# Two adapter layers on 8 cores: the first product takes raw x and gets the adapter's part added, loads in mixed order, third weight sum by accumulating DMAs

### What is the reference?

```python
def adapter0(x, A, B, ids):                       # rank 16, scaling 1
    z0 = einsum('bni,bri->bnr', x, B[ids])
    return einsum('bnr,bor->bno', z0, A[ids])

def linear_adapter1(x, weight, bias, A, B, scale, ids):
    base = einsum('bsi,oi->bso', x, weight) + bias
    low = einsum('bsi,bri->bsr', x, A[ids])
    return base + scale[ids][:, None, None] * einsum('bsr,bor->bso', low, B[ids])

x = x + adapter0(x, A0, B0, id0)                  # x: (8, 512, 2048), float32
x = x + linear_adapter1(x, weight, bias, A1, B1, scale, id1)
```

### What does the change do?

P1 now works on x as it arrives. Since the corrected x is x + A0 z0, the product of B11 with it is that with raw x plus (A0'B11) z0: `g_part` forms g = A0'B11 with eight more matmuls in each step of P1, and `g_times_z` adds g times z0 to P1's banks at the end. The matmuls of z0 stand between the steps of P1. The corrections begin in P1's sixth step, use two banks in place of three, and the last four stand in P2's first step. The first B11 tile comes in halves, and the loads of x and B11 are interleaved. `down`, `A0` and the split of late x tiles take the space of `w_raw` slots 2 to 5, `v_out` and `q_out`; a slot is loaded with B21 when its tenant is done. The third weight sum, B12 + B22, is made by a load and an accumulating DMA instead of two loads and an addition on VectorE.

```diff
-P1_ORDER = (0, 2, 1, 3, 4, 5, 6, 7)
+P1_ORDER = (0, 2, 4, 6, 1, 3, 5, 7)
 DIAGONAL = (0, 2, 5, 7)
 W_RAW = 6
 W_SPLIT = 5
-X_GROUPS = (1, 1, 2, 2, 2, 2, 2, 2, 1, 1)
-DOWN_AT = 5
-C_AT = 9
-UP_AT = 10
-CORRECTIONS = 3
+X_GROUPS = (1, 1, 1, 1, 2, 2, 2, 2, 2, 2)
+X_LATE = 4
+CORRECTION_ORDER = tuple(range(KH, KC)) + tuple(range(KH))
+CORRECTIONS = 2
+UP_ORDER = ((0, 1), (0, 0), (1, 0), (1, 1))
...
-WARM_UP = 14
-WARM_Z = 0
-WARM_END = 0
+WARM_UP = 24
...
+        with ExitStack() as tenants:
+            def early(name, shape, dt=F32R):
+                return tenants.enter_context(nc.sbuf_tensor(name, shape, dt))
+            early("raw_ahead", [P, W_RAW - 4, KQ, WIDTH], F32)
+            down = early("down", [P, KC, P])
+            A0 = early("A0", [P, KC, P])
+            xz_hi = early("xz_hi", [P, X_LATE, TOK])
+            xz_lo = early("xz_lo", [P, X_LATE, TOK])
+        w_raw = sb("w_raw", [P, W_RAW, KQ, WIDTH])
+        v_out = sb("v_out", [P, HP, PAIR, HT])
+        q_out = sb("q_out", [P, HP, PAIR, HT])
...
-        correction_banks = second[1:1 + CORRECTIONS]
+        correction_banks = (c_bank, z_bank)
+        g_banks = second[2:4]
...
+            def load_x(at):
+                k = sum(X_GROUPS[:at])
+                sp.dma_start(x_raw[:, k:k + X_GROUPS[at]], x_t[:, k:k + X_GROUPS[at]]).then_inc(x_landed[at], 16)
+            def load_b11(i):
                 sp.dma_start(sums[:, i], w_t[chunk(i, 0, 0)]).then_inc(b11_landed[i], 16)
+            load_x(0)
+            sp.dma_start(sums[:, 0, 0:2], w_t[chunk(0, 0, 0), :, 0:2]).then_inc(w0_landed, 16)
+            load_x(1)
+            load_x(2)
+            load_x(3)
+            sp.dma_start(sums[:, 0, 2:4], w_t[chunk(0, 0, 0), :, 2:4]).then_inc(b11_landed[0], 16)
+            load_b11(2)
+            load_x(4)
+            load_x(5)
+            load_b11(4)
+            load_x(6)
+            load_x(7)
+            load_b11(6)
+            load_x(8)
+            load_x(9)
+            for i in P1_ORDER[4:]:
+                load_b11(i)
             sp.dma_start(bias_sb[:], bias_t).then_inc(bias_landed, 16)
             def slot_free(use):
...
+                if use + W_RAW in (2, 3):
+                    sp.wait_ge(z_stepped, KC)
+                elif use + W_RAW in (4, 5):
+                    sp.wait_ge(w_used, STEPS)
+                elif 0 <= use < STEPS:
                     sp.wait_ge(w_ready, P2 * STEPS + use + 1)
-                elif use < 2 * STEPS:
+                elif use >= STEPS:
...
+            def round_g(at):
+                act.wait_ge(w_used, 6 + 2 * at)
+                nc.scalar.copy(g[:, at], g_banks[at][:]).then_inc(g_rounded, 1)
...
             round_z0()
...
+            round_w(4)
+            round_w(5)
             round_z1()
-            round_w(4)
+            round_w(6)
             round_up(1, 0)
+            round_w(7)
             round_up(1, 1)
+            round_w(8)
+            round_w(9)
+            round_xop(P2, 0)
+            round_w(10)
+            round_g(0)
+            round_xop(P2, 1)
+            negate_z()
+            round_w(11)
+            save_p1(0)
+            save_p1(1)
+            round_w(12)
+            round_g(1)
+            round_w(13)
+            save_p1(2)
+            save_p1(3)
+            round_xop(Q5, 0)
+            round_xop(Q5, 1)
...
+            def diagonal_t3(i):
+                dve.wait_ge(t3_added[i], 16)
+                add_diagonal(sums[:, i], i, t3_diag)
...
             rest_z0()
...
+            rest_w(4)
+            rest_w(5)
             rest_z1()
             diagonal_b11(5)
+            rest_w(6)
             diagonal_b11(7)
...
             rest_up(1, 0)
-            add_x1(14)
+            rest_w(7)
             rest_up(1, 1)
...
+            rest_w(8)
+            rest_w(9)
+            for m in range(4):
+                add_x1(m)
             rest_xop(P2, 0)
-            rest_w(7)
+            rest_w(10)
+            rest_g(0)
+            for m in range(4, 8):
+                add_x1(m)
             rest_xop(P2, 1)
+            rest_w(11)
+            for m in range(8, 12):
+                add_x1(m)
+            rest_w(12)
+            rest_g(1)
+            for m in range(12, 16):
+                add_x1(m)
+            sum_s3()
+            sum_s1()
+            rest_w(13)
+            rest_xop(Q5, 0)
+            rest_xop(Q5, 1)
...
+            def add_t3(i):
+                pool.wait_ge(t3_landed[i], 16)
+                pool.dma_start(sums[:, i], w_t[chunk(i, 1, 1)], accum_op=ALU.add).then_inc(t3_added[i], 16)
+            pool.wait_ge(b11_landed[P1_ORDER[-1]], 16)
             for n in range(STEPS):
                 add_to_sums(P1_ORDER[n], n, chunk(P1_ORDER[n], 1, 0))
             for n in range(HP):
@@ -791,16 +853,23 @@
                 add_to_sums(i, N6 * STEPS + i, chunk(i, 0, 1))
                 if i == 6:
                     store12(0)
...
+            store12(1)
+            add_t3(0)
+            add_t3(1)
+            store12(2)
+            add_t3(2)
+            add_t3(3)
+            store12(3)
+            for i in range(4, STEPS):
+                add_t3(i)
...
+            def correction(m):
+                k = CORRECTION_ORDER[m]
+                if m >= CORRECTIONS:
+                    pe.wait_ge(x1_added, m - CORRECTIONS + 1)
+                nc.tensor.matmul(correction_banks[m % CORRECTIONS][:], up[0:HALF, k * P:(k + 1) * P], z_rows[0:HALF],
                                  start=True, stop=True).then_inc(correction_done, 1)
+            def g_part(n):
+                i = P1_ORDER[n]
+                pair, slot = i // 2, n % W_SPLIT
+                to = g_banks[pair // 2][:, pair % 2 * WIDTH:(pair % 2 + 1) * WIDTH]
+                for kk in range(KQ):
+                    k = i % 2 * KQ + kk
+                    nc.tensor.matmul(to, A0[:, k], w_hi[:, slot, kk], start=k == 0 and pair % 2 == 0, stop=False,
+                                     skip_group_check=True)
+                    last = nc.tensor.matmul(to, A0[:, k], w_lo[:, slot, kk], start=False, stop=False,
+                                            skip_group_check=True)
+                last.then_inc(w_used, 1)
+            def g_times_z(n):
+                for h in range(PAIR):
+                    at = (PAIR * n + h) % KQ * P
+                    last = nc.tensor.matmul(first[n][:, h * HT:(h + 1) * HT], g[:, n // 2, at:at + P],
+                                            z_rows[:, 0:HT], start=False, stop=True, skip_group_check=True)
+                last.then_inc(p1_done, 1)
...
+            for kk in range(KQ):
+                pe.wait_ge(x_ready, kk + 1)
+                if kk == 0:
+                    pe.wait_ge(w0_ready, 1)
+                if kk == 2:
+                    pe.wait_ge(w_ready, 1)
+                step_k(0, kk)
+            pe.wait_ge(w_ready, 2)
+            for kk in range(KQ):
+                step_k(1, kk)
+            pe.wait_ge(down_ready, 2)
+            for k in range(4):
+                z_part(k)
+            pe.wait_ge(A0_ready, 1)
+            g_part(0)
+            g_part(1)
+            for k in range(4, 8):
+                z_part(k)
+            pe.wait_ge(w_ready, 3)
+            for kk in range(KQ):
+                step_k(2, kk)
+            g_part(2)
+            c_parts()
+            for k in range(8, 12):
+                z_part(k)
+            pe.wait_ge(w_ready, 4)
+            for kk in range(KQ):
+                step_k(3, kk)
+            g_part(3)
+            for k in range(12, 16):
+                z_part(k)
+            pe.wait_ge(w_ready, 5)
+            for kk in range(KQ):
+                step_k(4, kk)
+            g_part(4)
             pe.wait_ge(cleared, 2)
...
+            pe.wait_ge(z0_ready, 1)
+            cross_term()
             pe.wait_ge(up_ready, 1)
...
+            for n in range(5, STEPS):
                 pe.wait_ge(w_ready, n + 1)
...
+                if n == 7:
+                    pe.wait_ge(up_ready, 2)
                 for kk in range(KQ):
                     step_k(n, kk)
...
+                    if n > 5:
+                        correction((n - 5) * KQ + kk)
+                    elif kk == 0:
+                        correction(0)
+                    elif kk >= 2:
+                        if kk == 2:
+                            pe.wait_ge(z1_ready, 1)
+                        correction(kk - 1)
+                g_part(n)
...
+                if n == 5:
+                    correction(KQ - 1)
+                if n == 6:
+                    pe.wait_ge(g_ready, 1)
+                    g_times_z(0)
+                    g_times_z(1)
...
+                        if n == STEPS:
+                            correction(3 * KQ + kk)
+                    if n == STEPS:
+                        pe.wait_ge(g_ready, 2)
+                        g_times_z(2)
+                        g_times_z(3)
```

(168 more changed lines are left out.)

126 lines of the change are left out of this document (19 added, 107 removed).

### What did one profiled run look like?

One profiled execution on the slowest core, in us unless ns is written; L12 is line 12 of the kernel. 1 busy time (PEld: TensorE's weight loads), 2 busy tenths in 40 slices (PEclk: granted clock), 3 DMA queues, 4 the chain that ended last, 5 costly groups with the idle time before them and its releaser, 6 DMA issues.

```text
span 224.2 us, 3520 instructions; the slowest of 8 cores (221.3 to 224.2 us)
## 1 busy us (share of the span) xinstructions
PE 196.6 (88%) x1463; PEld 185.9 (83%) x1463; DVE 162.3 (72%) x193; ACT 96.4 (43%) x119; POOL 26.3 (12%) x38
## 2 busy tenths in 40 slices
PE   5009857958999899999999999999999999999992
PEld 5007626836769899999999999999999999999992
DVE  1349677383787999986778988968555999999322
ACT  2458542356305949448333352555333633333000
POOL 6300203011021101111000000143411100000000
PEclk9999995895799999999999999999999999999998
DMA  5999999999285797931005535389999766101422
GB/s 108 270 253 339 309 286 297 270 322 190 53 129 88 116 326 215 267 132 47 0 17 173 158 126 157 99 156 212 213 242 371 234 196 242 45 0 47 143 94 94
DMA packets 12911, 39.42 MB, mean 176 GB/s; under 512 B 1664, under 2 KB 3712, under 8 KB 12768
## 3 DMA queue, kind: packets, MB, share of 16 engines
q1 hardware_dynamic: 8576, 26.23, 36.7%
q0 software_dynamic: 3232, 11.93, 26.0%
q10 hardware_dynamic: 1088, 1.05, 1.4%
HBM read 35.01 MB, written 4.19 MB: 175 GB/s over the span
## 4 chain that ended last, share of the span: by engine, by line
PE 71%; DVE 4%; DVEq 1%; ACT 0%; issue 0%
PE bank L836 23%; PE bank L838 22%; PE bank L840 22%; PE bank L848 2%; DVE w_lo L569 2%; PE bank L816 1%; DVE up L515 1%; DVE x_raw L533 1%; DVE xs_lo L550 1%; DVEq L80 1%; ACT xs_hi L375 0%; DVE q_out L638 0%
## 5 line engine op out<-in xcount | busy, mean ns | idle before, releaser
L836 PE MATMUL bank<-xs_hi,w_hi 128*128 128x256 f32 x448 | 130.5, 291 | 7.1 <-DVE w_lo L569 4.6
L838 PE MATMUL bank<-xs_lo,w_hi 128*128 128x256 f32 x448 | 128.7, 287 | 0.0
L840 PE MATMUL bank<-xs_hi,w_lo 128*128 128x256 f32 x448 | 128.5, 287 | 0.0
L836 PEld LDWEIGHTS bank<-xs_hi,w_hi 128*128 128x128 f32 x448 | 87.8, 196 | 11.5 <-issue 6.1
L838 PEld LDWEIGHTS bank<-xs_lo,w_hi 128*128 128x128 f32 x448 | 87.9, 196 | 0.0
L840 PEld LDWEIGHTS bank<-xs_hi,w_lo 128*128 128x128 f32 x448 | 87.9, 196 | 0.0
L405 ACT CAST w_hi<-sums 128x1024 fp32r<-128x1024 f32 x40 | 41.7, 1048 | 53.3 <-PE bank L840 47.9
L569 DVE TENSOR_TENSOR w_lo<-sums,w_hi 128x1024 fp32r<-128x1024 f32 x40 | 48.7, 1222 | 16.7 <-ACT w_hi L405 16.3
L775 POOL DMA_DIRECT2D sums<-w_t x16 | 13.9, 867 | 91.2 <-DVE w_lo L569 91.2
L405 ACT CAST w_hi<-w_raw 128x1024 fp32r<-128x1024 f32 x16 | 16.5, 1045 | 18.7 <-DVE w_raw L556 11.8
L569 DVE TENSOR_TENSOR w_lo<-w_raw,w_hi 128x1024 fp32r<-128x1024 f32 x16 | 19.3, 1221 | 4.7 <-ACT w_hi L405 4.7
(11 more groups left out here) (70 smaller groups left out, 117.8 us busy)
## 6 DMA issues: line engine op xcount, KB each, us to landing
w_raw<-w_t SPq DMA_DIRECT2D x24, 512.0 KB, 5.4
sums<-w_t SPq DMA_DIRECT2D x16, 512.0 KB, 13.6
sums<-w_t POOLq DMA_DIRECT2D x16, 512.0 KB, 8.5
x_raw<-x_t SPq DMA_DIRECT2D x6, 512.0 KB, 13.7
out_t<-v_out POOLq DMA_DIRECT2D x8, 256.0 KB, 5.6
x_raw<-x_t SPq DMA_DIRECT2D x4, 256.0 KB, 11.5
out_t<-q_out ACTq DMA_DIRECT2D x4, 256.0 KB, 2.2
out_t<-p_up SPq DMA_DIRECT2D x4, 256.0 KB, 2.4
```

Of the source, the lines that this page charges most:

```text
L836: nc.tensor.matmul(to, w_hi[:, slot, kk, at], x_hi, start=begins, stop=False, skip_group_check=True)
L838: nc.tensor.matmul(to, w_hi[:, slot, kk, at], x_lo, start=False, stop=False, skip_group_check=True)
L840: last = nc.tensor.matmul(to, w_lo[:, slot, kk, at], x_hi, start=False, stop=False, skip_group_check=True)
```

### How fast was the old version?

| | before |
|---|---|
| time, median of 3 | 225.59 us |
| the profiled execution: its time / span of its slowest core | 226.03 us / 224.2 us |
| TensorE (PE) busy | 196.6 us, 88% |
| VectorE (DVE) busy | 162.3 us, 72% |
| ScalarE (ACT) busy | 96.4 us, 43% |
| moved by DMA | 39.42 MB, mean 176 GB/s |

### Did it help?

Run time went up by 12.0%.

| | before | after |
|---|---|---|
| time, median | 225.57 us (4 runs) | 252.55 us (4 runs, 251.71 to 253.12) |
| ratio | | 1.120, 95% interval 1.115 to 1.124 |
| the profiled execution: its time / span of its slowest core | 226.03 / 224.2 us | 253.10 / 251.0 us |
| TensorE (PE) busy | 196.6 us | 216.9 us |
| VectorE (DVE) busy | 162.3 us | 152.0 us |

What follows compares the result with a forecast made beforehand. It took TensorE to bound the kernel from the second product on, so only an earlier P2 could help. P2's second step at 74 us against 79.8 gave 225.6 - 5.6 = 220.0 us, range 214 to 226.

Steps and rivals of the forecast that it cites:

- nothing is won or lost from P2's second step on: From P2's second step to the end: TensorE-bound, 211 matmuls in 25 us, no idle time, so nothing can be won.
- the third weight sum by accumulating DMAs: After P2's second step: takes 8 adds of 1.22 us from VectorE, off the path; doubled landing time has about 17 us.
- The prediction's case for the other side: Sparse start keeps clock low, P2's fifth tile lands late, third sum stalls last product: 229 us; chance of slower 0.14.
- P1 ends at 61 us: End of P1: 57 us if TensorE never waited, plus 4 us for patchy clock, loads and VectorE's adds.
- 45 us of TensorE work: TensorE before P2, from about 12 us: 260 matmuls 30.8 us, z0 7.6, twelve corrections 5.2, the rest 1.5.
- the term of 4 us: Up to P1's end: 4 us for load rate, a 0.72 clock and two correction banks tied to VectorE's adds.
- its 0.43 us: Corrections on TensorE before P2: 0.43 us each, twelve of them, 5.2 us in all.
- 0.69 us an addition: VectorE's adds of corrections: 0.69 us each, tied to TensorE by two correction banks.
- P2's fifth tile of B21 holds TensorE up in P2's first step, until 10 us after P1's end: P2's first step: last corrections wait behind that tile's split; TensorE goes on about 10 us after P1, with work for 3.
- The terms named for it: The wait in P2's first step: load 5.4 us, split 1.04 + 1.22, rest of g 0.7, add 0.69.
- P2's second step was put 5.8 us earlier: Start of P2's second step: 61 + 13 = 74 us, against 79.8 before.

### Why was the prediction wrong?

It said 220.0 us, faster, with a range of 214 to 226 us; the kernel took 252.55 us. The main cause comes first, then its steps.

**The main cause.** The change lets P1 begin at 9.3 us, but puts work on the in-order queues of VectorE and ScalarE in an order in which TensorE waits for results that stand behind things it does not need yet. With nothing but the order in these two queues changed, at three places, the kernel took 231.60 us in place of 252.55: 21.0 of the 27.0 us lost. In the profiles TensorE's waits up to P2's second step fell by 15 us of these and its busy time by 6, since less of it ran at half clock. By itself, spreading the additions of corrections to x between the splits of weights gave 6.6 us (245.95), moving the last four additions ahead of the split of P2's fifth weight tile gave 7.6 us (244.92), both 13.2 us (239.36); taking P1's fourth to sixth weight tiles ahead of the roundings of c (the sums of A0'A1) and of z0 gave 7.8 us more. The Trainium skill says of these queues, in "PSUM — Partial Sum Buffer", section "Engine vs sequencer instructions", that those of ScalarE, VectorE and GpSimdE are strictly first in, first out. The traces agree: ScalarE stood 12.1 us before a weight tile that was still being loaded, with the rounding of g's second half behind it, which TensorE needed first.

**That nothing is won or lost from P2's second step on: held.** It is 144.4 us before and 144.35 us after. So the third weight sum by accumulating DMAs cost no time here, as the prediction had it, though 4.2 MB more go through them. The prediction's case for the other side had that sum stall the last product, which did not happen, and the sparse start keep the clock low, which did.

**That P1 ends at 61 us: wrong, it ended at 92.4 us.** This is the step that failed. It added up 45 us of TensorE work from 12 us on and gave 4 us to all waits, to the lower clock and to VectorE's additions together. P1 began even earlier (9.26 us, not 12). From there to P1's end TensorE was idle 18.8 us: 5.3 for weight tiles at the start (the second lands at 17.5 us), 2.4 and 3.6 up to the fourth and fifth steps, 7.45 in the sixth. What it was busy for took 64.3 us, not 45: the granted clock was 0.50 from 9 to 20 and from 72 to 85.5 us, and 0.70 to 0.84 in four other stretches. Weighted stretch by stretch with the granted clock, the 64.3 us are about 47 us at full clock (an estimate). So the sum of the work was nearly right, and the term of 4 us should have been about 36: 18.8 us of waits and about 17 of low clock. The rest is that a correction costs more than its 0.43 us: a quarter step with one takes 1.33 us at full clock and its six other matmuls 0.71 of it, so it is 0.62 us, 2.3 us more over twelve.

**Why the 4 us were so far off.** The prediction counted VectorE's work by the piece, 0.69 us an addition, and never laid its queue beside TensorE's. The diff has the order in plain sight: six splits and pieces of `up` stand ahead of the first addition, and TensorE's third correction needs that addition, since there are two banks. By the durations in the trace of the kernel before, 2 diagonals of 0.42, 4 splits of 1.22 and 2 pieces of 1.27 make 8.3 us; 7.45 us of wait were measured.

**That P2's fifth tile of B21 holds TensorE up in P2's first step, until 10 us after P1's end: held.** P1 ended at 92.4 us and TensorE went on at 102.4; the load took 6.42 us (5.4 was put), the two halves of the split 1.05 and 1.23. It was seen, sized and charged; with it taken away the kernel took 7.6 us less. The terms named for it (load, two halves of the split, g, one addition) add up to 9.1 us and not 10, and P2's second step was put 5.8 us earlier while 5.6 were taken off in the sum; neither matters beside the 31 us of P1's end.

**The clock.** An idle stretch costs twice: with the 7.45 us wait filled with matmuls of zeros, the corrections behind it came every 1.32 us and not every 2.30. But what that is worth at the end was 1.8 us only (250.73), since at full clock TensorE soon waits for VectorE, 1.9 us at the next place, and there the clock of four of the eight cores fell to 0.50, the slowest core among them. The Trainium skill's "TensorE: Matmul & The Clock Gate", section "What's actually happening", puts it so: "the default state is throttled, and activity releases the throttle". The clock in the traces agrees, 1.00 in the filled stretch and 0.50 after the empty one.

**What stays open.** With the three reorderings the kernel is still 5.9 us behind the kernel before (225.66 us on the same chip). Leaving out 48 of the 64 matmuls of A0'B11 did not bring it closer (231.70 us), but that does not clear the added arithmetic: the slowest core then ran at half clock for longer, and at the same mean clock of 0.937 the cores were some 3 us faster (219.8 to 221.9 us against 223.4 to 225.3). The trace of the kernel with the three reorderings shows VectorE busy 14.4 of 15 us from 50 to 65 us and then 15 us at half clock, of which TensorE was busy 13.5; at full clock that would be about 6.7 us less (an estimate). It also shows TensorE waiting 4.9 us for the second B11 tile. Whether fewer operations on VectorE, three banks for the corrections or an earlier second tile would win the rest was not tried.

### What carries over to other kernels?

When a change lets a stage begin earlier, the sum of the work is a lower bound and not an estimate: write the instruction orders of all the engines side by side, and for each matmul that needs a result look at what stands ahead of that result in its engine's queue. An instruction that waits for a late load belongs behind everything whose input is already there. And TensorE that is thinned out by short waits can run at half clock too: with the queues put in order none of its waits from 50 to 80 us was over 1.8 us, and its granted clock was still 0.50 from 65 to 80 us. So a start that is early and patchy can end later than one that is late and dense.

### What did the runs show of the hardware that was not expected?

The cores of one execution, with the same program, part ways in such a stretch. In the profiled execution of the kernel with a quarter of g the spans lie between 220.6 us (clock 0.953) and 229.3 us (clock 0.896). In the changed kernel all eight cores had the same 7.45 us wait and a clock of 0.50 after it, but the half clock lasted until about 86 us on cores 3 and 7 and ended between about 73 and 78 us on the other six; the time that counts is that of the unluckiest core. A kernel that rests on the clock coming back quickly pays for the slowest of eight.

A correction, a matmul with 64 rows between matmuls with 128, costs more than its columns: 0.62 us at full clock and 1.02 at half clock (2.30 less six times 0.213), where a matmul of as many columns and 128 rows followed the last one after 0.23 us at full clock. The Trainium skill's "TensorEngine Tiling (Array Packing)", section "Key Properties", says that a change of tiling mode drains TensorE. The trace agrees as far as it goes: there is more time around each such matmul than its columns need. That the 64 rows are the reason is not shown, since in no run here was a correction made with 128 rows for comparison.
